# The experts of a decoder block: pairs of blocks on halves of the array, and one block of instructions for all four groups

**Profile.** The page is one execution under the profiler, slowest core; times in us unless marked ns, Lnnn a source line. Parts: engine busy times, 40 slices in busy tenths (PEclk is TensorE's granted clock), DMA queues, the critical chain, the costliest instruction groups (busy, mean ns, idle before and its releaser), DMA issues. The chain is left out here.

```text
span 4215.9 us, 98351 instructions
## 1 busy us (share of the span) xinstructions
PE 3620.1 (86%) x38544; PEld 2268.8 (54%) x38544; DVE 1933.6 (46%) x4180; ACT 1688.2 (40%) x3575; POOL 1094.7 (26%) x1122
## 2 busy tenths in 40 slices
PE   8999979899999977699788888888826989898967
PEld 3333357677777743344455555555515767676633
DVE  0344445665556523100566676776732222222277
ACT  1333346665566500111566666666511222222211
POOL 0000000000000024100000037074377565647474
PEclk9999989999999988799899999999968999999988
DMA  5899966665556444433911012111003444444432
GB/s 176 324 398 399 390 256 239 222 252 203 187 219 223 168 144 155 153 141 125 351 60 46 16 58 76 49 67 36 25 30 100 131 114 126 119 120 125 122 107 94
DMA packets 372378, 668.94 MB, mean 159 GB/s; under 512 B 117232, under 2 KB 211632, under 8 KB 337200
## 3 DMA queue, kind: packets, MB, share of 16 engines
q1 hardware_dynamic: 271280, 546.21, 35.9%
q10 hardware_dynamic: 65792, 75.51, 5.1%
q0 software_dynamic: 34944, 42.01, 3.4%
HBM read 369.96 MB, written 293.60 MB: 157 GB/s over the span
## 5 line engine op out<-in xcount | busy, mean ns | idle before, releaser
L1096 POOL DMA_INDIRECT rows_in<-tokens_hid,moe_place x512 | 504.1, 985 | 820.5 <-DVEq L1755 657.4
L1843 POOL DMA_INDIRECT moe_gathered<-rows_out,moe_place x512 | 498.3, 973 | 165.8 <-issue 165.8
L1996 ACT ACTIVATE group_experts_middle<-group_experts_ps_middle 128x512 f32<-128x512 f32 x384 | 208.4, 594 | 598.5 <-PE group_experts_ps_middle L1949 592.8
L725 ACT ACTIVATE self_attend_probs<-self_attend_probs,self_attend_low 128x512 f32<-128x512 f32 x512 | 364.2, 714 | 172.9 <-DVE self_attend_low L790 172.9
L1963 PEld LDWEIGHTS group_experts_ps_result<-group_experts_second,group_experts_middle 128*128 128x128 f32 x3072 | 372.9, 192 | 90.0 <-issue 90.0
L1505 ACT ACTIVATE cross_probs<-cross_probs,cross_low 128x512 f32<-128x512 f32 x512 | 364.4, 713 | 136.7 <-DVE cross_probs L1604 136.4
L1346 PE MATMUL cross_ps_turned<-cross_ident,cross_probs 128*128 128x128 f32 x2048 | 289.1, 287 | 116.6 <-ACT cross_probs_t L1513 107.5
L790 DVE CUSTOM_DVE_ANT_0 self_attend_probs<-self_attend_ps_scores,self_attend_probs 128x512 f32<-128x512 f32 x512 | 329.7, 687 | 94.3 <-DMA self_attend_probs<-relative_scores 63.5
L1346 PEld LDWEIGHTS cross_ps_turned<-cross_ident,cross_probs 128*128 128x128 f32 x2048 | 239.1, 147 | 246.1 <-ACT cross_probs L1505 157.7
L1604 DVE TENSOR_SCALAR_CACHE_REDUCE cross_probs<-cross_ps_scores 128x512 f32<-128x512 f32 x512 | 331.1, 685 | 84.0 <-PE cross_ps_scores L1329 82.0
L1949 PE MATMUL group_experts_ps_middle<-group_experts_rows_t,group_experts_first 96*128 96x512 f32 x768 | 369.6, 604 | 0.0
(11 more groups left out here) (181 smaller groups left out, 5323.6 us busy)
## 6 DMA issues: line engine op xcount, KB each, us to landing
relative_scores<-self_project_staging SPq DMA_DIRECT2D x128, 1024.0 KB, 7.9
self_attend_probs<-relative_scores SPq DMA_DIRECT2D x128, 1024.0 KB
self_attend_shifted_v<-in_relative_v SPq DMA_DIRECT2D x16, 2096.0 KB
rows_in<-cross_zeros SPq DMA_DIRECT2D x4, 6144.0 KB
group_experts_rows<-rows_in SPq DMA_DIRECT2D x192, 128.0 KB
rows_out<-group_experts_result ACTq DMA_DIRECT2D x192, 128.0 KB
group_experts_first<-in_w SPq DMA_DIRECT2D x192, 64.0 KB
group_experts_second<-in_w SPq DMA_DIRECT2D x192, 64.0 KB
```

The source lines that it names most:

```text
L725: nc.scalar.activation(probs[quad % RING][:, g, :], probs[quad % RING][:, g, :], ACT.Exp, bias=low[:, quad % SETS, g:g + 1], scale=-1.0, a ...
L1096: pool.indirect_dma_start(out=rows_in, out_offset=bass.IndirectOffsetOnAxis(ap=routing.place[n][:, column:column + 1], axis=0), in_=tokens ...
L1843: pool.indirect_dma_start(out=self.rows[:, tile, n, part * SUB:(part + 1) * SUB], out_offset=None, in_=self.rows_out, in_offset=bass.Indir ...
L1996: nc.scalar.activation(middle[half][:, part, :], ps_middle[:, parts * half + part, :], ACT.Gelu).then_inc(activated, 1)
```

**Old kernel.**

| what | before |
|---|---|
| median of 3 runs | 4224.88 us |
| the profiled execution | 4217.6 us, span 4215.9 us |
| busy over the span: PE, PEld, DVE, ACT, POOL | 86%, 54%, 46%, 40%, 26% |
| granted TensorE clock, mean | 0.941 of full speed |
| stretch 3250 to 3580 us: PE busy, POOL busy, of 330 us | 317.40 us, 197.58 us |
| the same stretch: granted clock, DMA share, GB/s | 0.97, 0.44, 125 |
| busy TensorE in the experts, 768 and 3072 records (two to a product) | 369.6 us first product, 363.6 us second |
| one block's loads on SyncE's queue at a stage's start, row load to row load | 3.69 us (3391.86 to 3395.55) |

**Reference program.**

```python
H, E, K = (8, 16, 2)
h = x @ Wm + bm
t = h.reshape(bs * L_ * H, HD)                    # 32768 sub-tokens of 64
w = jax.nn.softmax(t @ expert_emb, axis=-1)
topw, topi = jax.lax.top_k(w, K)
hmid = jax.nn.gelu(jnp.einsum('td,edi->tei', t, W1) + b1, approximate=False)    # 64 -> 256
eo = jnp.einsum('tei,eio->teo', hmid, W2) + b2                                  # 256 -> 64
sel = jnp.take_along_axis(eo, topi[:, :, None], axis=1)
comb = (sel * topw[:, :, None]).sum(axis=1)
return comb.reshape(bs, L_, d) @ Wo + bo
```

**Patch.**

`run_experts` is called once and runs all 4 groups, 96 pairs of blocks, in one block of instructions. Two blocks go through together: their rows lie side by side on 128 partitions after one set of transposes; the first products of the two use rows 0 to 63 and 64 to 127 of the array, the second products columns 0 to 63 and 64 to 127, with the weights now stationary and 512 columns streaming. The result comes out transposed, gets the second bias on VectorE and is turned back by four transposes. The first bias moves into the Gelu's activation; weights and biases come packed in two arrays, four loads a pair. Row loads and stores now touch SBUF in runs of 64 values, as the two blocks of a pair alternate there. All engines but SyncE are unrolled. GpSimd dispatches group 3 and then gathers groups 0, 1 and 2, each as soon as that group's results are stored; only the loads of group 3 wait for the dispatch. Removed lines are left out below but for the calls.

```diff
-def run_experts(nc, stage, w_1, b_1, w_2, b_2, block_expert, rows_in, rows_out, beside):
+PACK_1, PACK_2 = HIDDEN + 1, HIDDEN // P * SUB + HIDDEN // P
+def run_experts(nc, pack_1, pack_2, routing, rows_in, rows_out, dispatch, gathers):
 ...
+    assert BLOCKS % 8 == 0
+    pairs = BLOCKS // 2
+    turns = pairs // slots
+    all_pairs = GROUPS * pairs
+        mem = Memory(nc, ctx, "experts")
+        rows = [mem.sbuf(f"rows{n}", [P, quarters, 2, SUB]) for n in range(slots)]
+        first = [mem.sbuf(f"first{n}", [P, PACK_1]) for n in range(slots)]
+        second = [mem.sbuf(f"second{n}", [P, 2, PACK_2]) for n in range(slots)]
+        rows_t = [mem.sbuf(f"rows_t{n}", [P, ROWS_AT_ONCE]) for n in range(2)]
+        middle = [mem.sbuf(f"middle{n}", [P, 2, parts, ROWS_AT_ONCE]) for n in range(2)]
+        out_t = [mem.sbuf(f"out_t{n}", [P, ROWS_AT_ONCE]) for n in range(2)]
+        result = [mem.sbuf(f"result{n}", [P, quarters, 2, SUB]) for n in range(2)]
+        ps_middle = mem.psum("ps_middle", [P, 2, parts, ROWS_AT_ONCE])
+        ps_out = mem.psum("ps_out", [P, ROWS_AT_ONCE])
+        ps_back = mem.psum("ps_back", [P, ROWS_AT_ONCE])
 ...
+            def load_pair(group, at, slot):
+                for n in range(2):
+                    number = 2 * at + n
+                    sp.dma_start(rows[slot][:, :, n, :],
+                                 by_partition(rows_in[group], number * (ROWS_AT_ONCE * SUB),
                                               [[quarters * SUB, P], [SUB, quarters], [1, SUB]])
                                  ).then_inc(rows_arrived[slot], 16)
+            def load_weights(group, at, slot):
+                for n in range(2):
+                    expert = sp.value_load(routing[group].block_expert[0:1, bass.ds(2 * at + n, 1)],
+                                           min_val=0, max_val=EXPERTS - 1)
+                    sp.dma_start(first[slot][n * SUB:(n + 1) * SUB, :],
+                                 by_partition(pack_1, expert * (SUB * PACK_1), [[PACK_1, SUB], [1, PACK_1]])
+                                 ).then_inc(weights_in[slot], 16)
+                    sp.dma_start(second[slot][:, n, :],
+                                 by_partition(pack_2, expert * (P * PACK_2), [[PACK_2, P], [1, PACK_2]])
+                                 ).then_inc(weights_in[slot], 16)
+            for slot in range(slots):
+                load_pair(0, slot, slot)
+                load_weights(0, slot, slot)
+            for group in range(GROUPS):
+                if group == GROUPS - 1:
+                    for n in range(2):
+                        sp.wait_ge(dispatch.sent[n], PER_TILE * TOKEN_TILES // 2)
+                with sp.Fori(1 if group == 0 else 0, turns) as turn:
+                    for slot in range(slots):
+                        at = slots * turn + slot
+                        sp.wait_ge(turned, at + (pairs * group - slots + 1))
+                        stand(sp, alone)
+                        load_pair(group, at, slot)
+                        sp.wait_ge(biased, at + (pairs * group - slots + 1))
+                        stand(sp, alone)
+                        load_weights(group, at, slot)
         @block.gpsimd
         def _(pool):
             identity_matrix(pool, nc, ident, ident_zeroed, ident_ready)
+            dispatch.send(pool)
+            for group, gather in enumerate(gathers):
+                for n in range(2):
+                    pool.wait_ge(stored[n], 32 * (pairs // 2) * (group + 1))
+                gather.send(pool)
         @block.tensor
         def _(pe):
+            def transpose(pair):
+                slot = pair % slots
+                pe.wait_ge(rows_arrived[slot], 32 * (pair // slots + 1))
+                if pair >= 2:
+                    pe.wait_ge(turned_copied, pair - 1)
+                for q in range(quarters):
+                    last = nc.tensor.transpose(ps_turned[:, pair % 2, q * P:(q + 1) * P],
+                                               rows[slot][:, q, :, :].rearrange("p n e -> p (n e)"), ident[:, :])
                 last.then_inc(turned, 1)
+            def first_product(pair, part):
+                slot = pair % slots
+                if part == 0:
+                    pe.wait_ge(turned_copied, pair + 1)
+                    pe.wait_ge(weights_in[slot], 64 * (pair // slots + 1))
+                for n in range(2):
+                    if pair > 0:
+                        pe.wait_ge(activated[n], parts * (pair - 1) + part + 1)
+                    nc.tensor.matmul(ps_middle[:, n, part, :],
+                                     first[slot][n * SUB:(n + 1) * SUB, part * P:(part + 1) * P],
+                                     rows_t[pair % 2][n * SUB:(n + 1) * SUB, :],
+                                     start=True, stop=True).then_inc(multiplied[n], 1)
+            def second_product(pair):
+                slot = pair % slots
+                if pair > 0:
+                    pe.wait_ge(biased, pair)
                 for part in range(parts):
+                    for n in range(2):
+                        pe.wait_ge(activated[n], parts * pair + part + 1)
+                        last = nc.tensor.matmul(ps_out[n * SUB:(n + 1) * SUB, :],
+                                                second[slot][:, n, part * SUB:(part + 1) * SUB],
+                                                middle[pair % 2][:, n, part, :],
+                                                start=(part == 0), stop=(part == parts - 1), skip_group_check=True)
+                        if part == parts - 1:
+                            last.then_inc(produced[n], 1)
+            def turn_back(pair):
+                pe.wait_ge(biased, pair + 1)
+                if pair > 0:
+                    pe.wait_ge(back_copied, pair)
+                for q in range(quarters):
+                    last = nc.tensor.transpose(ps_back[:, q * P:(q + 1) * P], out_t[pair % 2][:, q * P:(q + 1) * P],
+                                               ident[:, :])
+                last.then_inc(backed, 1)
             pe.wait_ge(ident_ready, 1)
+            for step in range(-2, all_pairs + 1):
+                if step + 2 < all_pairs:
+                    transpose(step + 2)
+                if 0 <= step + 1 < all_pairs:
+                    first_product(step + 1, 0)
+                if step >= 1:
+                    turn_back(step - 1)
+                if 0 <= step + 1 < all_pairs:
+                    first_product(step + 1, 1)
+                if 0 <= step < all_pairs:
+                    second_product(step)
         @block.scalar
         def _(act):
+            def activate(pair):
+                slot = pair % slots
+                if pair >= 2:
+                    for n in range(2):
+                        act.wait_ge(produced[n], pair - 1)
                 for part in range(parts):
+                    for n in range(2):
+                        act.wait_ge(multiplied[n], parts * pair + part + 1)
+                        nc.scalar.activation(middle[pair % 2][:, n, part, :], ps_middle[:, n, part, :], ACT.Gelu,
+                                             bias=second[slot][:, n, parts * SUB + part:parts * SUB + part + 1]
+                                             ).then_inc(activated[n], 1)
+            def store(pair):
+                group, at = pair // pairs, pair % pairs
+                act.wait_ge(back_copied, pair + 1)
                 stand(act, alone)
+                for n in range(2):
+                    act.dma_start(by_partition(rows_out[group], (2 * at + n) * (ROWS_AT_ONCE * SUB),
+                                               [[quarters * SUB, P], [SUB, quarters], [1, SUB]]),
+                                  result[pair % 2][:, :, n, :]).then_inc(stored[pair % 2], 16)
+            act.wait_ge(weights_in[0], 64)
+            for step in range(-1, all_pairs + 2):
+                if 0 <= step + 1 < all_pairs:
+                    activate(step + 1)
+                if step >= 2:
+                    store(step - 2)
+            for n in range(2):
+                act.wait_ge(stored[n], 16 * all_pairs)
         @block.vector
         def _(dve):
+            def copy_turned(pair):
+                dve.wait_ge(turned, pair + 1)
+                if pair >= 2:
+                    for n in range(2):
+                        dve.wait_ge(multiplied[n], parts * (pair - 1))
+                nc.vector.tensor_copy(rows_t[pair % 2][:, :], ps_turned[:, pair % 2, :]).then_inc(turned_copied, 1)
+            def add_bias(pair):
+                for n in range(2):
+                    dve.wait_ge(produced[n], pair + 1)
+                if pair >= 2:
+                    dve.wait_ge(backed, pair - 1)
+                nc.vector.tensor_scalar(out_t[pair % 2][:, :], ps_out[:, :],
+                                        first[pair % slots][:, HIDDEN:HIDDEN + 1], None, ALU.add).then_inc(biased, 1)
+            def copy_back(pair):
```

(126 more changed lines are left out.)

10 lines of the change are left out of this document (removed).

**After the run.** Change in run time: -3.3%.

The kernel after takes 4084.52 us (median of 4 runs, 4077.44 to 4089.14) against 4224.16 us before (4 runs as well), a ratio of 0.9669 with a 95% interval of 0.9647 to 0.9690. The profiled execution has a span of 4079.3 us, 136.6 less than before. The experts' stretch, from the first identity to the finish's, shrinks by 140.5 us; it starts 2.4 us later than before in that execution, behind parts of the program that the change doesn't touch, and the finish behind it takes 1.5 us more (218.2 for 216.7).

What follows compares the result with a forecast made beforehand. GpSimd's dispatch and three gathers were to bound the experts: 658 us, about 670 with waits and barrier, replacing 814.7. The 145 us saved, less 7 taken back, gave 4087 us, 4070 to 4130 in 8 of 10 cases.

Steps and rivals of the forecast that it cites:

- TensorE set the old pace, and halves of the array run at once: Expert stages: TensorE started a block every 3.89 us; two half-array products should run at once, as in self-attention's scores.
- A pair costs TensorE 4.3 us: Paired expert products: 1.72 + 1.72 + 2 x 0.43 us on TensorE instead of 7.8, 413 us for 96 pairs.
- the sum's 0.43: Term for one set of transposes on TensorE, 0.43 us, counted twice in a pair's 4.3 us.
- SyncE's queue paces a pair at 5.5 to 6 us: Expert loads: SyncE's queue probably sets the pairs' pace, 530 to 580 us in all, still below GpSimd's work.
- The path moves to GpSimd: 658 us of transfers and some 12 of waits and barrier: Experts' stretch: one dispatch and three gathers in a row, 166 + 3 x 164 us, about 670 with waits and barrier.
- Each gather finds its group stored as long as a pair takes under 6.8 us: GpSimd's gathers of groups 0, 1 and 2: no waiting for stored results if a pair stays under some 6.8 us.
- Seven microseconds taken back for an idle TensorE and fuller DMA queues: 7 us off the saving, for a finish starting on an idle TensorE and DMA queues with more and shorter runs.
- the forecast 670: Predicted length in us of the experts' stretch, replacing 814.7: GpSimd's transfers plus last landings and barrier.
- Dispatch and gathers in a row as the form of the gain: GpSimd in the experts: dispatch of group 3 and three gathers run in a row; about 670 us replace 814.7, 145 saved.
- The strongest way to the other side, short runs of 256 bytes that choke the DMA queues: Row loads and stores: a pair over 8.5 us; at 9 us, 864 for 96 pairs, about 4290 total; slower: chance 0.03.

**Why the prediction was right, and where its steps were off.**

The time came out at 4084.5 us where 4087 was predicted, 4070 to 4130. The main cause of the gain: with two products at a time on halves of the array, a group's 24 pairs of blocks take some 145 us (6.04 each), less than GpSimd's 128 indirect transfers of 1.29 us, 165. So the experts' stretch falls from 814.7 us to the 674.3 of GpSimd's dispatch and three gathers. With the same pairs computed on the whole array, all else left as in the change, the kernel took 4170.6 us beside 4223.4 for before; with the pairs kept and the single block split into four calls again, it took 4076.9 beside 4217.9, the change's share of before (0.966 and 0.967). That the halves would do it without the packed loads of the change isn't shown: before, a block's loads took SyncE 3.69 us, so I estimate 7.4 us a pair for them, more than GpSimd's transfers leave room for.

- **TensorE set the old pace, and halves of the array run at once.** Right. A block took 3.89 us before. In the change two first products take 1.06 us with their gap (3306.28 to 3307.34), while the same two take 1.72 in the kernel with whole-array products (3357.25 to 3358.97).

- **A pair costs TensorE 4.3 us.** Too low: it is 5.16, measured in a kernel that loads weights for the first four pairs alone, so that no load holds TensorE up. Each set of transposes takes 0.58 us to the next work instead of the sum's 0.43, each pair of first products 1.06 instead of 0.86, the four second products 1.87 instead of 1.72. The 0.86 us too many come with five changes of the array's division in a pair, from the whole of it to halves of its rows or columns and back, some 0.17 us each on average. With all products on the whole array these gaps are gone: the transposes, the same instructions, take 0.44 again. The Trainium skill, in "TensorEngine Tiling (Array Packing)", section "Tiling Modes", states that changing the tiling mode drains TensorE; the trace agrees in where the gaps lie, and no run separates a drain from another cost of the change of division.

- **SyncE's queue paces a pair at 5.5 to 6 us.** Nearly: 6.04 on average. With weights loaded only for the first four pairs, a pair took 5.16 us and TensorE was done 154 us before the finish, but the experts' stretch was only 10 us shorter than in the change (664.4 us; the kernel took 4073.3 us beside 4217.9 for before).

- **The path moves to GpSimd: 658 us of transfers and some 12 of waits and barrier.** Right but for 4 us, 674.3 measured: 164.6 for the dispatch, 494.7 for the gathers, 10 for a wait and 5 for the two ends. With the last of the three gathers left out the kernel took 4012.8 us beside 4217.9 for before, which is some 70 less than the change.

- **Each gather finds its group stored as long as a pair takes under 6.8 us.** This step failed for the first one, which waited 9.98 us at a pace of 6.04. The sum left out the filling, and the order of ScalarE's program: the last result of the group lay ready at 3351.2 us, before GpSimd was free at 3352.5, but its stores were issued from 3357.62 on, behind the Gelus of the third pair after it, and the gather began 3.5 us after the last issue. The next two gathers found their groups stored.

- **Seven microseconds taken back for an idle TensorE and fuller DMA queues.** Too many: the finish took 1.5 us more than before (218.2 for 216.7). TensorE came to the finish idle in the kernel before as well, for 15.91 us, and its first transposes took 1.09 us in both, against 0.60 later on; the granted clock was 0.60 on average ahead of them before (3996 to 4011.4 us) and 0.50 in the change (3861 to 3875):

```profile
4011.40 1.09 PE L2129 MATMUL mixture_ps_turned<-mixture_ident,moe_gathered 128*128 128x128 f32 x4 [15.91 <-DVE moe_gathered L2203]
...
3873.47 1.09 PE L2131 MATMUL mixture_ps_turned<-mixture_ident,tokens_gathered 128*128 128x128 f32 x4 [90.81 <-DVE tokens_gathered L2205]
```

  The first line is of the kernel before, the second of the change. These 5.5 us too many and the 4.3 that the stretch took beyond the forecast 670 nearly cancel: that the forecast met the time within 3 us is partly luck.

- **Dispatch and gathers in a row as the form of the gain.** The sum was right, but the row isn't what earns it. With the pairs in four calls each stage was 167 to 169 us, GpSimd's transfers with a barrier, 672.8 in all. One block with the old products took 4172.6 us, about 45 less than before; on top of the pairing the block brought nothing, because GpSimd's work was then the longest of every stage: TensorE was done with the first call's pairs 155.8 us after its start.

- **The strongest way to the other side, short runs of 256 bytes that choke the DMA queues.** Not met: a pair took 6.04 us, not over 8.5. The program's packets under 512 bytes doubled, from 117,232 to 236,848, and the DMA share rose from 0.44 to 0.71 in the experts, yet a transfer by GpSimd went on costing 1.29 us.

**What to carry to other kernels.**

Before speeding up the engine that sets a stage's pace, add up what each other engine issues in that stage: the gain ends at the longest of these chains, here 128 indirect transfers of 1.29 us a group, and here it could be read from the profile of the kernel before. Merging stages into one free-running block pays for as much as one engine's filling and draining was exposed; when another engine is busy the whole of each stage, little is left to win (here nothing: 672.8 us in four calls, 674.3 in one block). Where a group's results are handed on, look at what the storing engine's program puts ahead of the last store.

**What the runs showed of the hardware that was not expected.**

- Going from whole-array transposes to products on halves and back cost about 0.17 us at each change on average, 0.86 us of a pair's 5.16; none of it appears when transposes and whole-array products follow each other, where a pair takes 7.75 us and two of the old blocks took 7.78.
- Issuing a row load of 128 KB took SyncE 0.33 us before (3351.50 us of its trace); two of them, in runs of 256 bytes instead of 1 KB on the SBUF side, took 1.37 us. The two took 1.30 us already as the first loads of the experts' stretch (3186.89 us), with a DMA share of 0.25 (3185 to 3190 us), so fuller queues aren't needed for it; no run changes the length of the runs alone.
- A TensorE that had stood idle for over 150 us cost the finish next to nothing. In the kernel that loads weights for the first four pairs alone, 0.50 of its clock was granted from 3710 to 3858 us, the lower of its two levels (1.2 GHz of 2.4), and the finish took 217.9 us; before, 15.91 us of idling stood ahead of it, and it took 216.7.
